# GpSimd's order in one attention step: the gate's product before a row send, and a wait in front of the affine products

**Trace summary.** How to read it: one execution, slowest core, us unless ns; L and a number is a source line. 1 busy time by engine, 2 the same in 40 slices (tenths; PEclk the granted TensorE clock), 3 DMA queues, 4 the chain that set the end, 5 groups by cost and what they waited for, 6 DMA issues and landing times.

```text
span 505.6 us, 14869 instructions
## 1 busy us (share of the span) xinstructions
PE 449.2 (89%) x4187; PEld 344.1 (68%) x4187; DVE 397.0 (79%) x1369; ACT 299.7 (59%) x871; POOL 354.4 (70%) x494
## 2 busy tenths in 40 slices
PE   4669999999999899989999999789999979999980
PEld 4235656676666566657566666469989979999970
DVE  7889998878978877886787788876876766565787
ACT  1245667767767766666757656547655535656640
POOL 1234678777789998988888888855777767545560
PEclk9898999999999999999999999889999979999995
DMA  8400001111112121112110011013223332222836
GB/s 305 98 21 12 23 16 53 41 54 42 41 52 59 49 65 42 59 54 60 31 30 28 23 38 34 28 46 80 75 76 75 84 109 81 78 69 67 264 123 187
DMA packets 35663, 35.04 MB, mean 69 GB/s; under 512 B 6413, under 2 KB 29424, under 8 KB 35456
## 3 DMA queue, kind: packets, MB, share of 16 engines
q1 hardware_dynamic: 28096, 20.40, 15.1%
q0 software_dynamic: 4320, 8.47, 5.0%
q10 hardware_dynamic: 3168, 5.23, 3.2%
HBM read 18.72 MB, written 11.61 MB: 60 GB/s over the span
## 4 chain that ended last, share of the span: by engine, by line
PE 55%; DVE 16%; POOL 12%; issue 9%; ACT 3%; DMA 2%; ACTq 2%; DVEq 1%; SPq 1%; POOLq 0%
PE SS L1720 10%; PE O L1731 5%; PE M L1731 5%; PE O L1577 5%; POOL expert_in L761 4%; PE PV L1532 3%; PE SX L1528 3%; PE SX L1553 3%; PE M L1631 3%; PE M L1633 3%; PE TA L1603 2%; PE O L1565 2%; POOL gg L781 2%; DVE Pm L983 2%; POOL k L703 2%
## 5 line engine op out<-in xcount | busy, mean ns | idle before, releaser
L636 ACT ACTIVATE Pm<-SS,smallt 128x128 f32<-128x128 f32 x284 | 81.4, 369 | 59.0 <-PE SS L1720 46.9
L825 POOL DMA_INDIRECT expert_out<-kp,state x71 | 73.3, 1033 | 46.8 <-DVE kp L1352 35.5
L1720 PE MATMUL SS<-zT_all 128*128 128x128 f32 x568 | 76.0, 277 | 0.0
L1720 PEld LDWEIGHTS SS<-zT_all 128*128 128x128 f32 x568 | 70.2, 195 | 0.0
L983 DVE TENSOR_TENSOR Pm<-SX,cst 128x1024 f32<-128x1024 f32 x32 | 39.1, 1222 | 12.5 <-PE SS L1553 11.7
L1577 PE MATMUL O<-Pm,vs 128*17 128x128 f32 x1024 | 48.7, 282 | 0.0
L546 ACT ACTIVATE nt<-x_all,nshift,nrs 128x128 f32<-128x128 f32 x56 | 27.3, 488 | 30.8 <-POOL nshift L723 30.8
L1577 PEld LDWEIGHTS O<-Pm,vs 128*17 128x17 f32 x1024 | 19.6, 97 | 34.3 <-issue 33.0
L703 POOL TENSOR_TENSOR k<-ex,rk 128x256 f32<-128x256 f32 x32 | 20.5, 640 | 31.3 <-DVE rk L950 29.9
L1731 PE MATMUL M<-w2T,Pm 128*128 x280 | 38.3, 281 | 3.9 <-ACT Pm L636 3.9
L1731 PE MATMUL O<-w2T,Pm 128*128 x288 | 39.3, 280 | 2.5 <-ACT Pm L636 2.0
(11 more groups left out here) (284 smaller groups left out, 1253.1 us busy)
## 6 DMA issues: line engine op xcount, KB each, us to landing
state<-expert_in SPq DMA_DIRECT2D x71, 65.0 KB, 1.9
kp<-k SPq DMA_DIRECT2D x32, 112.0 KB
x_all<-in_x_dram SPq DMA_DIRECT2D x8, 256.0 KB, 6.7
w1T<-in_W1T_dram SPq DMA_DIRECT2D x8, 256.0 KB, 3.0
w2T<-in_W2T_dram SPq DMA_DIRECT2D x8, 256.0 KB, 3.4
y_all<-expert_out ACTq DMA_DIRECT2D x4, 512.0 KB, 4.9
out_dram<-x_all SPq DMA_DIRECT2D x6, 256.0 KB
expert_out<-kp,state POOLq DMA_INDIRECT x71, 2.7
```

The costliest lines, as they stand in the source:

```text
L636: act.activation(hT[:, u % 2, k, :], S[u % 2][:, k * P:(k + 1) * P], ACT.Gelu, bias=smallt[:, bass.ds(e * 4 + k + SM_B1, 1)]).then_inc(s[" ...
L825: pool.indirect_dma_start(Y, bass.IndirectOffsetOnAxis(ap=xt[:, t % AHEAD_ROWS, D + 1:D + 2].bitcast(I32), axis=0), ys[:, u, :], None, bou ...
L1720: ins = pe.matmul(S[u % 2][:, k * P:(k + 1) * P], w1s[:, u % 4, k * P:(k + 1) * P], xT[:, u % 4, :], start=True, stop=True)
```

**Starting point.**

- median of three runs: 507.63 us (507.29 to 508.1)
- the profiled execution, its own time: 507.53 us
- its span: 505.6 us, mean granted clock 0.967
- busy: TensorE, VectorE, ScalarE, GpSimd: 449.2, 397.0, 299.7, 354.4 us
- GpSimd busy, of 40 us from 170 to 210: 35.67 us
- the gate's product (L781), 32 times: 25.0 us, mean 782 ns, idle before it 11.9 us
- the send (L761), twice 32 times: 32.9 and 32.6 us, mean 1028 and 1019 ns
- the first key product (L703), 32 times: 20.5 us, mean 640 ns, idle before it 31.3 us

**Reference program.**

```python
h = _layernorm(x) * (1 + ca) + sa
x = x + ga * attn(h)
h = _layernorm(x) * (1 + cb) + sb
x = x + gb * ffn(h)
# attn, what the change touches
k = softmax(k); k = (1 - smear) * k + smear * k_prev      # the "key sum"
attn = tril(einsum(q, k) * mask); norm = 1 / (attn.sum(-1) + eps)
o = einsum(attn * norm, v)
out = _ln(silu(p) * o @ W_out, out_ln_w, out_ln_b)        # silu(p) * o is the gate's product
# ffn: top 2 of 8 experts by x @ Wg.T, softmax of the two, gelu MLP with 512 hidden
```

**Change tried.** GpSimd does the gate's product before the early send of the step, not after it. Behind the send, and in front of the affine products, it waits until VectorE has made `kf` of the next step. The same instructions are issued, with that wait added.

```diff
                     pool.tensor_tensor(heads(kw[:, :]), heads(kf[:, b % 2, 0:P]), bcast(cst[:, C_WK:C_WK + HD], DH),
                                        ALU.mult).then_inc(s["kw"], 1)
-                sends(c, b, True)
                 if n > 0:
                     gate(n - 1, (b - 1) % B)
+                sends(c, b, True)
+                if n + 1 < NT:
+                    until(pool, s["kf"], n + 2)
                 if n > 0 and not last:
                     affine_products(n - 1, (b - 1) % B)
                 if n + 1 < NT:
```

**Forecast.** GpSimd and TensorE were taken to bound a step together. Nineteen steps at 0.4 us give 7.6 us at most, less 2.5 us for a longer gate, leaving 5.1 us; forecast 502.5 us, range 499.5 to 506.6.

**Effect.** The edit hardly moved the run time (-0.44%).

The changed kernel takes 506.39 us (median of 20 runs, 503.92 to 507.86), the kernel before 508.17 us in as many. The ratio is 0.9956, 95% interval 0.9938 to 0.9973: faster by 0.44%, about 2.2 us (the two medians alone are 1.8 us apart). The ratio leaves out executions in a second, slower state, here one of the kernel before at 516.45 us. The profiled execution took 505.33 us (span 503.4 us, mean granted clock 0.973), 2.2 us less than the one of before, so the two traces show the whole difference.

What follows compares the result with a forecast made beforehand.

Steps and rivals of the forecast that it cites:

- TensorE's wait for the gate: In steps with an early send, TensorE's 0.95 us standing for the gate's product goes, as the gate ends before its transposes.
- The gain of the steps, 5.1 us: Over nineteen steps with an early send, at most 7.6 us gained less 2.5 us given back, leaving 5.1 us.
- the idle time before the keys: GpSimd's idle time before the key product is used up, about 0.4 us in each of 19 steps, 7.6 us at most.
- a longer gate: The gate, now beside kf, may stretch from 0.73 to 0.86 us; 19 x 0.13 = 2.5 us goes back.
- the affine products start where they did: On GpSimd the send moves behind the gate, its own work does not shrink, and the affine products keep their start.
- late av with the send behind a waiting gate: In steps with VectorE router work, 0.2 us more in each of 19 gives 511.4 us; slower by over 0.2%: 0.09.
- The clock: A denser TensorE may be granted less clock; no size or separate chance was given.
- The added wait: GpSimd's wait for kf costs nothing: kf ends well before the affine products, in the first steps before the gate's end too.

**Why the prediction was right in direction and wrong in size.**

**The main cause.** The kernel is faster because the gate's product no longer stands behind a send of about 1.05 us. In steps 13 to 30 that is worth 4.67 us in the traces (179.75 to 175.08 us). It is faster by only 2.2 us, for two reasons. One of the nineteen moved sends, that of step 31, now makes step 32 start about 1.2 us late; 0.77 us of it show between the two traces, as the kernel before lost 0.4 us to half clock in that step. And in the changed kernel's trace TensorE's half clock lies over the handover to the experts (from step 32 to the first expert scatter), which grows by 1.96 us (13.40 to 15.36).

**TensorE's wait for the gate: right.** The prediction had the gate start right behind av (VectorE's output, which the gate reads) and TensorE's 0.95 us go. In the changed kernel the gate starts about 1.92 us after the first mask in most steps, where it had been 2.4 to 3.7. TensorE's wait for it in steps 13 to 30 falls from 9.8 to 0.8 us. With the order changed and no wait added, steps 13 to 30 took 175.41 us, with the wait alone added to the old order 180.69.

**The gain of the steps, 5.1 us: close in sum, its terms off.** The prediction let the idle time before the keys go (0.4 us in each of 19 steps, 7.6 us) and gave 2.5 us back for a longer gate. The idle time was larger, 10.2 us, and 8.8 of it went; but 3.6 us came back as idle time before the gate, which can't start before av and for which the prediction had no term, and 1.6 us as a longer gate. These leave 3.6 of the 4.67 us; the rest is in smaller waits of GpSimd, whose whole idle time in steps 13 to 30 fell from 22.6 to 16.6 us while its busy time rose from 157.2 to 158.5. That the sum came so close is in part luck. The gain is not even either, though the prediction had one figure for every step. The steps in which TensorE had waited for the gate got shorter by 5.6 us together, the best by 0.96 (one, step 15, got 0.25 longer). Five had no such wait before (14, 18, 22, 26 and 29): three of them got 0.30 us longer, two stayed the same.

The gate takes 0.84 us in most steps where kf, VectorE's key sum, starts 0.16 us ahead of it, and 0.72 to 0.74 where kf runs at another time. It goes the other way as well: in one step of the changed kernel kf started 0.11 us behind the gate and took 0.90 us, not 0.41:

```profile
203.98 0.73 POOL L781 TENSOR_TENSOR gg<-av,ps_ 128x256 f32<-128x256 f32 x1
204.09 0.90 DVE L963 TENSOR_TENSOR kf<-k,kp 128x256 f32<-128x256 f32 x1 [0.74 <-DMA kp<-k]
```

The Trainium skill, SBUF — State Buffer, section "SBUF: two separate sides", has GpSimd and a VectorE instruction with two SBUF inputs share a port pair, of which the one that starts first holds the other off. The trace agrees in direction: here whichever starts second is the longer one, by 0.1 us for the gate and 0.5 us for kf. It does not agree in full: the gate loses less than the 0.25 us for which kf still runs, and in steps 17 and 27, where kf started 0.3 us ahead, both were longer (kf 0.63 to 0.64 us, the gate 0.91).

**The step that failed: "the affine products start where they did".** It was read from one step and carried to all nineteen. In that step the products (np in the rows) followed GpSimd's `kw` by 2.43 us before and 2.53 after. But counted from each step's first mask they start later in eighteen of the nineteen steps: by 0.1 to 0.6 us in eleven, by 0.8 to 0.9 in six (13, 14, 18, 22, 26 and 29), and by 1.16 in step 31. GpSimd now reaches the gate ahead of av and waits, and the send comes on top. In step 31, the last with a moved send, this lies on the path. There VectorE makes the tile list for the experts ahead of its first mask, there is no kw, and GpSimd stands idle for av. The old order sent a row in that time; the gate came 0.76 us after av began. The same stretch in the changed kernel, GpSimd's and VectorE's timeline:

```profile
319.17 0.20 POOL L723 TENSOR_TENSOR nshift<-nmean,nrs 128x2 f32<-128x2 f32 x1
...
319.83 0.42 DVE L972 TENSOR_TENSOR av<-M,den 128x256 f32<-128x256 f32 x1
...
320.33 0.84 POOL L781 TENSOR_TENSOR gg<-av,ps_ 128x256 f32<-128x256 f32 x1 [0.97 <-ACT nt L546]
...
321.34 1.05 POOL L761 DMA_INDIRECT expert_in<-work,desti  x1 [0.17 <-issue]
...
322.43 0.74 POOL L736 TENSOR_TENSOR np<-nt,grow 128x256 f32<-128x256 f32 x1
...
324.59 0.45 POOL L753 TENSOR_TENSOR x_all<-x_all,y_all 128x128 f32<-128x128 f32 x1
...
325.08 0.29 DVE L1100 BATCH_NORM_STATS2 nst<-x_all 128x6 f32<-128x128 f32 x1 [2.21 <-POOL x_all L753]
...
328.37 1.23 DVE L985 TENSOR_TENSOR Pm<-SX,cst 128x1024 f32<-128x1024 f32 x1 [1.39 <-issue]
```

And in the kernel before:

```profile
324.46 1.03 POOL L761 DMA_INDIRECT expert_in<-work,desti  x1 [0.16 <-issue]
...
324.76 0.42 DVE L970 TENSOR_TENSOR av<-M,den 128x256 f32<-128x256 f32 x1
...
325.52 0.74 POOL L781 TENSOR_TENSOR gg<-av,ps_ 128x256 f32<-128x256 f32 x1
326.21 0.73 POOL L736 TENSOR_TENSOR np<-nt,grow 128x256 f32<-128x256 f32 x1
...
328.38 0.45 POOL L753 TENSOR_TENSOR x_all<-x_all,y_all 128x128 f32<-128x128 f32 x1
...
328.86 0.29 DVE L1098 BATCH_NORM_STATS2 nst<-x_all 128x6 f32<-128x128 f32 x1 [0.40 <-POOL x_all L753]
...
332.54 1.23 DVE L983 TENSOR_TENSOR Pm<-SX,cst 128x1024 f32<-128x1024 f32 x1 [1.78 <-PE SS L1553]
```

Counted from each step's first mask (318.42 and 323.36 us), the gate starts 0.25 us earlier (1.91, not 2.16), but np 1.16 us later (4.01, not 2.85) and the x sum 1.15 us later (6.17, not 5.02). The row names ScalarE's nt for the 0.97 us ahead of the gate, but the gate does not read nt; av ended at 320.25, 0.08 us ahead of it. VectorE's statistics of x wait for the x sum (2.21 us, where it had been 0.40), and its router work and the first mask of step 32 stand behind them: the mask starts 3.29 us after the statistics. In the kernel before it started 3.68 us after them, since it waited for scores that TensorE made at half clock; that is the 0.4 us. With extra transposes that kept TensorE at full clock step 31 took 8.80 us in the old order, 9.98 in the new, and 8.81 with this one send put back. The prediction did name this way as the strongest against it, late av with the send behind a waiting gate; it priced it at 0.2 us in each of 19 steps where it was 1.2 us in one, and left it out of its sum.

**The clock: named, but without a price.** The prediction said that a denser TensorE may be granted less clock, and left this out of its sum too. It is the larger part of what was lost, 1.96 us in the two traces. The rows do not show a fall behind denser work: the falls in steps 31 and 32 come a little after waits. In step 32 of the changed kernel:

```profile
329.65 0.41 PE L1579 MATMUL O<-Pm,vs 128*17 128x128 f32 x8 [1.27 <-DVE Pm L985]
331.07 0.44 PE L1605 MATMUL TA<-cst,gg 128*128 128x128 f32 x2 [1.01 <-POOL gg L781]
```

TensorE waited 1.27 and 1.01 us, from 328.38 and 330.06 us, and was granted 0.50, the lower level of 1.2 GHz, from about 332.8 to 339.7 us. The kernel before waited at most 0.72 us at a time in step 32; its half clock began at about 325.5 us, behind a wait of 1.76 us in step 31, and was over by 332.3. The changed kernel had that wait in step 31 as well, with half clock from about 322.6 to 326.0 us that cost nothing. Where the fall comes differs from trace to trace: with the order changed and no wait added TensorE also waited 1.01 us for the gate in step 32, but its half clock had come from 321.7 to 328.5 us and none followed. The price of half clock over the handover can be read from the eight traces. The handover took 13.29 to 13.40 us in the six without half clock there (the kernel before, the wait alone, the order alone, the old order with its waits filled, and step 31's send put back, with and without filling), 14.02 us in one with half clock from about 330.5 to 333.9 us (the changed kernel with its waits filled), and 15.36 us in the changed kernel's own with 6.8 us of it. With the send of step 31 back and the waits filled, no half clock fell between 34 and 402 us.

The Trainium skill, TensorE: Matmul & The Clock Gate, section "What's actually happening", has only two levels, the lower one following idle time of the array. The traces agree: whole microseconds read 0.50 or 1.00, but for those in which a stretch begins or ends, and the first expert tile's eight products took 2.00 us at the one and 1.06 at the other.

**How far this goes.** Putting step 31's send back moved the measured ratio from 0.9956 to 0.989, or 3.4 us, to 502.87 us, near the 502.5 forecast for the change as a whole. The traces explain 1.2 us of it by step 31 and up to 2.0 us by the handover. The intervals are wide, and in how many of the unprofiled runs the half clock fell on the handover is not known, so the split of the medians stays open; for the two profiled executions it is 4.94 us gained up to step 31, 0.77 lost in it and 1.96 at the handover. That the waits of step 32 brought the fall there is an inference from the order of the rows: filling them shortened the stretch and did not remove it. The first to the last scatter took the same 146.9 us in both, though the kernel before had half clock from about 407.6 to 414.3 us and the changed one none there: TensorE did not set the end there.

**The added wait: right for the changed kernel, not quite alone.** GpSimd's wait for kf in front of the affine products was forecast to cost nothing. Without it the changed kernel took 505.68 us, ratio 0.9973 against 0.9956 with it, intervals overlapping. In the old order it cost 0.3% (1.0005 to 1.0058), for a reason left open.

**What to carry to other kernels.**

An instruction of no urgency in front of an urgent one is either in the way or fills a wait, and that can differ from step to step: before moving it in a loop, look at the irregular steps (the first, the last, those with extra work on another engine), and move it only where somebody waits for the urgent one and its operand is ready. Here 18 moves gained 4.7 us together, all of it in steps where TensorE had waited, three of them cost 0.3 each, and the nineteenth lost 1.2. A wait of 1 to 2 us on TensorE can also cost later, by half clock on work that stands on the path, as here over the handover, so compare the granted clock of each stretch before explaining a difference by the order of work.

**What was not expected of the hardware.**

- The same half clock costs very different amounts by its place: 6.8 us of it over the handover took 1.96 us, and 6.8 us of it in step 31 took 0.4 us (9.18 and 8.80 us). In the trace with step 31's send put back alone, 3.4 us of it fell in step 29, which took 2.4 us more than in the changed kernel (11.86, not 9.46); 0.7 of that had come before the clock fell. Among the expert tiles no price can be seen: from first to last scatter the eight traces took 146.83 to 147.96 us, 146.87 and 147.96 with 6.7 to 6.8 us of half clock, 146.88 and 147.75 with none.
- Filling a wait moved the fall rather than removing it when a later wait stayed: with the changed order and TensorE's waits filled, it still waited 1.95 us for step 32's mask and fell at about 330.5 us; with the step's send put back, the mask 1.2 us earlier and a wait of 0.63 us, it did not fall.
- kf and the gate lengthen each other unevenly, mostly 0.1 us when the gate is second and up to 0.5 us when kf is.
